# CIN kernel: TensorE makes a granule's products of GpSimd's low parts after the whole and high parts of the next granule; ScalarE's first wait removed

### What is the reference?

```python
h = x
for i, (W, b) in enumerate(zip(Ws, bs)):      # W0 (128, 32*32), W1 (128, 64*32), W2 (1, 64*32)
    z = einsum('bhd,bmd,ohm->bod', h, x, W.reshape(O, H, F))
    z = relu(z + b[None, :, None])
    if i < n_layers - 1:
        h, direct = z[:, :O // 2, :], z[:, O // 2:, :]
    else:
        direct = z
    directs.append(direct)
out = sum(concatenate(directs, axis=1), axis=-1)     # (512, 129)
```

### Which lines change?

`contract` no longer makes the products of POOL's low parts. A new `contract_lo` makes them, and `close` calls it, with the stacked product of granule 0, and counts `granule_done`. The loop calls `close` of a granule after the whole tiles, the high parts and DVE's split tile of the following granule, and for the last granule after the loop. The final product of each group closes the accumulation as before, and every count comes in the same order. Layer 2 and the turn of the sums stand where they stood, which is now behind the close of the preceding granule and ahead of that of the granule just contracted. ACT's wait for the second load of the layer 0 weights, ahead of its first `leave_hidden0`, is dropped.

```diff
--- before.py
+++ after.py
@@ -280,14 +280,13 @@
 
         @block.tensor
         def _(pe):
-            def contract(i, j, acc, w, w_hi, w_lo, closes):
+            def contract(i, j, acc, w, w_hi, w_lo, begins):
 
                 n, parts, parts_d = number(i, j), split(i, j), dve_split(i, j)
                 whole = GROUP - parts_d
                 pe.wait_ge(prod_ready, n + 1)
                 for t in range(parts, whole):
-                    mm = pe.matmul(acc[:, :], w[t], prod[:, place(j), t, :], start=closes[0] and t == parts,
-                                   stop=closes[1] and not parts and t == GROUP - 1)
+                    pe.matmul(acc[:, :], w[t], prod[:, place(j), t, :], start=begins and t == parts, stop=False)
                 if parts:
                     pe.wait_ge(hi_ready, splits_to(i, j))
                     for t in range(parts):
@@ -300,23 +299,24 @@
                     pe.matmul(acc[:, :], w_lo[whole], hi_d[:, at, :], start=False, stop=False)
                     pe.wait_ge(lo_d_ready, d)
                     pe.matmul(acc[:, :], w_hi[whole], lo_d[:, at, :], start=False, stop=False)
-                if parts:
-                    pe.wait_ge(lo_ready, splits_to(i, j))
-                    for t in range(parts):
-                        mm = pe.matmul(acc[:, :], w_hi[t], lo[j][:, t, :], start=False,
-                                       stop=closes[1] and t == parts - 1)
+
+            def contract_lo(i, j, acc, w_hi, ends):
+
+                pe.wait_ge(lo_ready, splits_to(i, j))
+                for t in range(split(i, j)):
+                    mm = pe.matmul(acc[:, :], w_hi[t], lo[j][:, t, :], start=False,
+                                   stop=ends and t == split(i, j) - 1)
                 return mm
 
             def tiles(w, first):
                 return [w[:, first + t, :] for t in range(min(GROUP, w.shape[1] - first))]
 
             def layer0(i, acc):
-                contract(i, 0, acc, tiles(w0a, 0), tiles(w0_hi, 0), tiles(w0_lo, 0), (True, False))
+                contract(i, 0, acc, tiles(w0a, 0), tiles(w0_hi, 0), tiles(w0_lo, 0), True)
 
             def layer1(i, j, acc):
                 first = (j - 1) * GROUP
-                contract(i, j, acc, tiles(w1s, first), tiles(w1_hi, first), tiles(w1_lo, first),
-                         (j == 1, j == GRANULES - 1)).then_inc(granule_done, 1)
+                contract(i, j, acc, tiles(w1s, first), tiles(w1_hi, first), tiles(w1_lo, first), j == 1)
 
             def opening(i, acc):
 
@@ -364,27 +364,40 @@
                 if i == 1:
                     pe.wait_ge(w0_lo_ready, 2)
                 layer0(i, acc0)
-                pe.wait_ge(stack_lo_ready, (i + 1) // 2)
-                pe.matmul(acc0[:, :], w0_hi[0:STACKED, GROUP + (i + 1) % 2, :], stack[:, :], start=False,
-                          stop=True).then_inc(granule_done, 1)
+
+            def close(i, j):
+
+                if j == 0:
+                    contract_lo(i, 0, acc0, tiles(w0_hi, 0), False)
+                    pe.wait_ge(stack_lo_ready, (i + 1) // 2)
+                    pe.matmul(acc0[:, :], w0_hi[0:STACKED, GROUP + (i + 1) % 2, :], stack[:, :], start=False,
+                              stop=True).then_inc(granule_done, 1)
+                else:
+                    contract_lo(i, j, acc1[i % 2], tiles(w1_hi, (j - 1) * GROUP),
+                                j == GRANULES - 1).then_inc(granule_done, 1)
 
 
             opening(1, u)
+            ahead = None
             for i in range(chunks):
                 for j in order(i):
+                    if j == 0 and i == 0:
+                        continue
                     if j == 0:
-                        if i:
-                            layer0_next(i)
-                        continue
-                    if j == 1 and i > 1:
-
-                        pe.wait_ge(h2_ready, i - 1)
-                        pe.wait_ge(direct1_ready, i - 1)
-                    if i == 0 and j in (1, 3):
-                        pe.wait_ge(w1_loaded[j // 2], 16)
-                    if i == 0:
-                        pe.wait_ge(w1_lo_ready, j)
-                    layer1(i, j, acc1[i % 2])
+                        layer0_next(i)
+                    else:
+                        if j == 1 and i > 1:
+
+                            pe.wait_ge(h2_ready, i - 1)
+                            pe.wait_ge(direct1_ready, i - 1)
+                        if i == 0 and j in (1, 3):
+                            pe.wait_ge(w1_loaded[j // 2], 16)
+                        if i == 0:
+                            pe.wait_ge(w1_lo_ready, j)
+                        layer1(i, j, acc1[i % 2])
+                    if ahead:
+                        close(*ahead)
+                    ahead = (i, j)
                     if j == U_AFTER and i and i % 2 == 0:
                         if i > 2:
                             pe.wait_ge(v_ready, i // 2 - 1)
@@ -668,7 +682,6 @@
                 act.wait_ge(w1_loaded[half], 16)
                 act.activation(w1_hi[:, some, :], w1s[:, some, :], ACT.Copy).then_inc(w1_hi_ready, 1)
 
-            act.wait_ge(w0_loaded[1], 16)
             leave_hidden0(0)
             for i in range(chunks):
                 if i == 0:
```

### Where does the old version spend its time?

One profiled execution on the slowest core, in us unless ns is written; L12 is line 12 of the kernel. 1 busy time (PEld: TensorE's weight loads), 2 busy tenths in 40 slices (PEclk: granted clock), 3 DMA queues, 4 the chain that ended last, 5 costly groups with the idle time before them and its releaser, 6 DMA issues.

```text
span 508.8 us, 6043 instructions
## 1 busy us (share of the span) xinstructions
PE 499.6 (98%) x1982; PEld 362.2 (71%) x1982; DVE 477.1 (94%) x440; ACT 395.8 (78%) x477; POOL 480.0 (94%) x167
## 2 busy tenths in 40 slices
PE   8999999999999999999999999999999999999996
PEld 6456777777777777777777777777777777777774
DVE  3889999999999999999999999999999999999882
ACT  0768887969778797887969788796987879788861
POOL 0698999999999999999999999999999999999992
PEclk9999999999999999999999999999999999999998
DMA  8998898798898978898788889879889898897600
GB/s 307 416 378 324 339 339 318 277 324 319 288 354 287 325 303 302 331 323 334 287 323 290 300 336 346 310 264 321 325 289 351 304 316 303 310 329 289 232 15 22
DMA packets 23646, 153.32 MB, mean 301 GB/s; under 512 B 2688, under 2 KB 4864, under 8 KB 7488
## 3 DMA queue, kind: packets, MB, share of 16 engines
q1 hardware_dynamic: 23616, 152.94, 81.7%
HBM read 152.67 MB, written 0.26 MB: 301 GB/s over the span
## 4 chain that ended last, share of the span: by engine, by line
PE 89%; DMA 6%; ACT 1%; POOL 1%; SPq 1%; DVE 1%; issue 0%; DVEq 0%; ACTq 0%
PE acc L289 20%; PE acc L306 18%; PE acc L294 18%; PE acc L295 17%; PE acc L300 4%; PE acc L299 4%; PE acc L302 4%; DMA xo<-in_x_other 3%; PE u L343 3%; DMA xn<-in_x_near 2%; POOL lo L586 1%; PE acc L368 1%; ACT hi L596 1%; DVE prod L410 0%; SPq L228 0%
## 5 line engine op out<-in xcount | busy, mean ns | idle before, releaser
L586 POOL TENSOR_TENSOR lo<-prod,hi 128x1536 fp32r<-128x1536 f32 (+2 forms) x158 | 474.0, 3114 | 3.2 <-ACT hi L596 3.2
L596 ACT ACTIVATE hi<-prod 128x1536 fp32r<-128x1536 f32 (+2 forms) x158 | 205.8, 1303 | 37.8 <-DVE prod L410 36.7
L294 PE MATMUL acc<-hi,w_hi 128*128 128x512 f32 x407 | 211.5, 520 | 0.0
L410 DVE TENSOR_TENSOR prod<-xo,h 128x1536 f32<-128x1536 f32 (+1 forms) x96 | 186.1, 1938 | 2.0 <-PE acc L306 0.9
L295 PE MATMUL acc<-hi,w_lo 128*128 128x512 f32 x407 | 159.7, 392 | 0.0
L306 PE MATMUL acc<-lo,w_hi 128*128 128x512 f32 x407 | 119.3, 392 | 2.0 <-POOL lo L586 2.0
L294 PEld LDWEIGHTS acc<-hi,w_hi 128*128 128x128 f32 x407 | 76.4, 188 | 42.9 <-issue 25.2
L295 PEld LDWEIGHTS acc<-hi,w_lo 128*128 128x128 f32 x407 | 76.6, 188 | 42.2 <-issue 30.5
L289 PE MATMUL acc<-prod,w1s 128*128 128x512 f32 x204 | 104.3, 596 | 0.8 <-POOL w_lo L580 0.5
L306 PEld LDWEIGHTS acc<-lo,w_hi 128*128 128x128 f32 x407 | 76.2, 188 | 20.1 <-POOL lo L586 3.3
L410 DVE TENSOR_TENSOR prod<-xn,shared 128x2048 f32<-128x2048 f32 x30 | 68.3, 2278 | 1.7 <-issue 1.7
(11 more groups left out here) (54 smaller groups left out, 323.6 us busy)
## 6 DMA issues: line engine op xcount, KB each, us to landing
xo<-in_x_other SPq DMA_DIRECT2D x96, 1024.0 KB, 5.2
xn<-in_x_near SPq DMA_DIRECT2D x30, 1280.0 KB, 5.5
xp<-in_x_pair SPq DMA_DIRECT2D x15, 384.0 KB, 8.0
xt<-in_x_cols SPq DMA_DIRECT2D x16, 128.0 KB, 7.8
xn<-in_x_near SPq DMA_DIRECT2D x2, 768.0 KB, 6.7
xn<-in_x_near SPq DMA_DIRECT2D x2, 512.0 KB, 7.2
w1s<-in_w SPq DMA_DIRECT2D x2, 512.0 KB, 11.2
w_small<-in_w SPq DMA_DIRECT2D x1, 547.5 KB, 5.5
```

The lines of the kernel that those rows point to most:

```text
L294: pe.matmul(acc[:, :], w_hi[t], hi[j][:, t, :], start=False, stop=False)
L410: dve.tensor_tensor(prod[:, place(j), 0:whole, :], fields[:, 0:whole, :], by.unsqueeze(1).broadcast_to([P, whole, CHUNK]), ALU.mult).then_ ...
L586: pool.tensor_tensor(lo[j][:, some, :], prod[:, place(j), some, :], hi[j][:, some, :].bitcast(F32), ALU.subtract).then_inc(lo_ready, 1)
L596: act.activation(hi[j][:, some, :], prod[:, place(j), some, :], ACT.Copy).then_inc(hi_ready, 1)
```

### What were the times without the change?

| | |
|---|---|
| time, median of 3 runs (lowest, highest) | 510.37 us (510.04, 510.75) |
| the profiled execution's own time | 510.65 us |
| its span | 508.8 us |
| PE busy | 499.6 us (98%) |
| POOL busy | 480.0 us (94%) |
| DVE busy | 477.1 us (94%) |
| ACT busy | 395.8 us (78%) |
| granted PE clock, mean | 0.997 of full speed |
| PE waiting for POOL's low parts (L306) | 2.0 us in 3 waits, the longest 1.0 us |

### Did it help?

The edit cost 3.4% of the run time.

The changed kernel takes 527.86 us (median of 4, 526.04 to 529.12) against 510.43 us before: a ratio of 1.0337, 95% interval 1.0320 to 1.0355. The forecast was 511.5 us. The profiled execution took 527.21 us, its span is 525.4 us against 508.8.

The account below looks back on a forecast made before the run. The prediction took PE to bound the kernel from 60 us to 495 us, with changes only at start and end: 2.6 + 0.46 - 1.9 = 1.2 us slower, 511.5 us, range 510.2 to 512.4.

Parts of the forecast that it names:

- The direction: Whole kernel: slower, given a chance of 0.52, against 0.36 for the same and 0.12 for faster.
- The step that failed: Middle: later granule_done counts hold DVE back, but its products are some 5 us ahead of PE; priced at nothing.
- both waits for POOL's low parts: Start: PE's two waits go behind another granule's products; 1.9 us of stalls, idle times 1.03 and 0.31 us included.
- 0.46 us come back: Start: two low products of (0, 4) now stand behind PE's wait for DVE's low part of (1, 1); 0.46 us lost.
- 1.4 us early: After the start: PE is 1.4 us early; if the end costs less than counted, these stay, at 509.0 us.
- the table load: Start: it leaves ACT's path at 13 us, but what it frees ends in other waits; priced at 0.
- the new wait at the turn: End: PE's turn waits for DVE's sum, ending at 494.95; PE idles 2.3 us, about 2.6 with the two releases.

### Why was the prediction wrong?

The forecast was 511.5 us, 1.2 us slower; measured were 527.86 us against 510.43, 3.4% slower. The direction was right, the size was not.

**The main cause, which the forecast priced at nothing.** Deferring a granule's low products also defers its `granule_done`, by the main part of the next granule, some 2.5 us. Two of these counts feed ACT's read of `direct` out of `acc0`, and PE may not begin layer 0 of the next chunk before that read. From the close of granule 2 to that layer 0 the kernel before had 2.7 us to spare in odd chunks. The change took 3.2: 2.5 by the later close, and 0.7 because PE comes to layer 0 three low products sooner. So PE waited in each odd chunk: a pair of chunks took 30.90 us for 30.30, 7.8 us over thirteen pairs, nearly half of the 16.6 us. The longer way goes from the close of granule 2 over DVE's product for that granule in the next chunk, the stacked product and its high part. With granule 2 alone closed at once, right behind its own main part, a pair fell to 30.51 us. With granule 0 alone closed at once it stayed at 30.85. With both closed at once, the turn moved behind the main part of (31, 3) and ACT's wait kept, it was 30.22 us, and the kernel took 510.58 us against 510.97 for the kernel before. So granule 2's close is the larger way. The second is granule 0's: ACT reads the one half of `acc0` behind it (`hidden0`), and `direct` later in its order. With granule 0 still deferred and all else the same that last kernel took 515.98 us and 30.50 us a pair.

**The step that failed.** The forecast said that later counts hold DVE back in the middle, but that its products are some 5 us ahead of PE, and so cost nothing. The 5 us are true of the products: the tightest, that for layer 0 in even chunks, ended at 287.46 us and PE took it at 292.41. They are not the slack of the whole ring: a count that PE gives goes over DVE and ACT back to PE, and the slack on that way was 2.7 us, 1.6 in front of DVE's product and 1.1 in front of PE. That PE hardly waits in the steady state showed that every such ring had some slack, not how much.

**Start, the waits for POOL.** The forecast took both waits for POOL's low parts (1.9 us) as gone (the two triples are 0.13 and 0.14 us longer than 0.84, not 0.12; the 1.9 stay), and they are: PE waits 0.0 us for POOL in the changed kernel. It also said that 0.46 us come back behind DVE's low part of granule (1, 1), so that PE would be 1.4 us early. With ACT's wait kept, granule 2 closed at once and the turn later it was 0.9: the stacked product of chunk 2 started at 54.30 us, 51.84 without the 2.46 us of the main part that now stands ahead of it, against 52.71. There DVE's low part of (1, 1) itself came at 35.57 us and not at 35.08. And what is won there does not last: in chunk 3 of the kernel before, `direct` was read at 65.40 us and PE came to layer 0 at 65.50, with nothing to spare. With granules 0 and 2 closed at once PE waited 1.26 us at that place and came at 65.64. That these 1.4 us would be kept to the end is a second step that failed. In the changed kernel the wait there was 2.0 us long, as DVE had become 3.0 us late: 1.4 by the subtraction below, 1.6 mostly in waiting for ACT, which stood 3.47 us in front of the later close of granule (1, 0). The start cost 3.7 us in all (1.6 and 2.1).

**Start, the table load.** The forecast priced it at 0. Dropping the wait alone, in the kernel before, cost 1.3 us (511.67 against 510.33). POOL came a microsecond earlier and still had 1.6 us to go in one of its subtractions when DVE came to its one subtraction of two SBUF operands; in the kernel before it had 0.1 us to go. DVE's took 1.9 us and not 0.47, and the low part that PE waits for came 1.2 us later (36.29 for 35.08). In the changed kernel PE waited 3.77 us there, and the clock fell to its lower level behind the wait, in both kernels, for 1.6 us more; the forecast had no term for either.

**The end.** The forecast found the new wait at the turn and its size: PE waits for DVE's sum, 2.6 us by the forecast and 2.59 measured. It left out the clock. Behind the wait the products stood 0.43 us apart and not 0.23, until about 515 us, which cost another 2.7. With the turn behind the main part of granule (31, 3) the wait was gone, the products behind it ran at full speed, and the kernel took 521.98 us, 5.9 less for 5.3 in this account. The Trainium skill, TensorE: Matmul & The Clock Gate, "Wait — 56ns, not 53.3ns?", gives N ÷ 1.2 GHz between starts while the clock is low, 427 ns for 512 columns; the trace agrees with its 0.43 us. The fall does not come every time: in the kernel where ACT reads `direct` ahead of the high parts of granule 1 PE waited 2.92 us at the same place in the profiled execution, 522.15 us, and the products behind it stood 0.23 us apart, while the slowest of the other executions of that kernel took 525.25 us at a mean granted clock of 0.984 for 0.996.

### What carries over to other kernels?

When products move behind other work, the count that follows them moves too: list every wait on that count, follow each one round until it comes back to the engine that gives it, and compare the delay with the slack of the whole way: the engine's own work between giving the count and needing what comes back, less the time of the way over the others. Do it also where buffers are given back and not only where data arrives, and add to the delay what the giving engine now comes sooner. An engine without idle time shows that no way is longer than its own work, not by how much; here 3.2 us met 2.7. A gain at the start is worth nothing if another way holds the engine soon after. And a wait of 2.6 to 3.8 us on a TensorE that was busy may have to be priced higher, with the products behind it at half speed for a while; here that cost up to 2.7 us more.

### What did the runs show of the hardware?

- A DVE subtraction on 32 x 256 elements from two SBUF tensors always began while POOL was in a subtraction, and ended 0.28 to 0.34 us after POOL began its next one, in all nine profiled kernels. It took 0.47 us where POOL's next began 0.13 us behind DVE's start, 0.69 and 0.89 where it was 0.36 and 0.57, and 1.85 to 1.91 where it was 1.6. That is a hold until POOL's running subtraction is over, and not a slower rate. The Trainium skill, SBUF — State Buffer, "SBUF: two separate sides", has the rule that a VectorE operation with two SBUF inputs and a GpSimd operation that reads SBUF share a pair of ports as an exclusive lock, and that the one that starts second is blocked; the traces agree. DVE's products for layer 1 read one operand from PSUM, and the mean of the largest group (L410 before, L424 after) was 1.94 us in both kernels, with POOL 94% and 92% busy.
- The TensorE clock fell to its lower level behind waits of 3.77 us (at 36 us) and 2.59 us (at 509 us) in the changed kernel, and behind one of 2.83 us in the kernel before without ACT's wait. It did not fall behind waits of 2.92 us (at 507 us, `direct` read early) and 1.88 us (at 36 us, ACT's wait kept).
- With the wait for the weights gone, ACT's table load ran at 0.73 us, 1.28 us long, instead of at 12.95 us behind the wait for PE.
